# A transformer block on eight cores: the order of tiles and work at the start, at the middle and in the last output columns

## The edit

1. Last 512 output columns: the third and fourth quarter of w3 are taken together per tile, so tile after tile completes within them. The first 512 columns' sums are taken when these are scaled. The last two tiles of the second chunk are added to the residual on VectorE, not on GpSimd. Of the casts for the next chunk, those due with the last quarter stand on VectorE behind the scaling of the sixth tile.
2. First chunk of the first part: its nine tiles come in the order of three groups, so that six serve the first 8 q products; loads and transposes are reordered to match.
3. Between the parts: the second norm on ScalarE has its own place in the order (`wx`), projections 6 and 7 use other PSUM banks, and the transposes of tiles 4 to 7 come before the feed-forward steps 2 to 5.

```diff
@@ -33,7 +33,10 @@
             m = np.concatenate([128 * 9 + _rows_of_group(par), np.arange(1280, NKV)])
-        out += [3 * m + w for w in range(3)]
+        tiles = [3 * m + w for w in range(3)]
+        if c == 0:
+            tiles = [np.concatenate(tiles).reshape(9, 128)[i] for i in TILE0]
+        out += tiles
     out.append(np.array([0]))
@@ -77,6 +80,7 @@
       [(1728, 192, 0), (1920, 128, -1)]]
+TILE0 = [0, 1, 3, 4, 6, 7, 2, 5, 8]
 LAGA = 4
@@ -98,12 +102,12 @@
     q = lambda c: [("q", c, s, ot) for s in range(2) for ot in range(8)]
-    early = [("t", i) for i in range(9)]
-
-    t_after, i = [3, 5, 7, 8, 9, 11, 12, 13, 15], 9
+    early = [("t", i) for i in range(6)]
+
+    t_after, i = [1, 2, 4, 6, 7, 8, 10, 11, 13, 14, 15, 15], 6
     for n, it in enumerate(q(0)):
         early.append(it)
-        if n in t_after:
+        for _ in range(t_after.count(n)):
             early.append(("t", i))
@@ -144,10 +148,12 @@
         x2.insert(n, ("wn", r))
-    late += x2 + [("ldf", 1)] + s(63, 65) + [("wo", 2), ("wn", 2), ("wo", 3)] + s(65, 68) + [("wn", 3), ("ld",)]
-    late += [("wo", 4), ("cast", 28), ("xt", 2), ("wn", 4), ("wo", 5), ("cast", 29), ("xt", 3), ("wn", 5), ("wo", 6)]
-    late += [("cast", 30)]
+    late += x2 + [("ldf", 1)] + s(63, 65) + [("wo", 2), ("wn", 2), ("wo", 3)] + s(65, 68)
+    late += [("wx", 2), ("wn", 3), ("wx", 3), ("ld",)]
+    late += [("wo", 4), ("cast", 28), ("xt", 2), ("wn", 4), ("wx", 4), ("xt", 3), ("wo", 5), ("cast", 29), ("wn", 5)]
+    late += [("wx", 5), ("wo", 6), ("cast", 30)]
     for r in range(2):
+        late.insert(late.index(("wn", r)) + 1, ("wx", r))
         late.insert(late.index(("wo", r + 1)) - 1, ("xt", r))
@@ -162,7 +168,7 @@
 FIRST_LOADS = [(s[0], int(s[1:])) for s in
-               ("x0 x1 w0 x2 x3 w1 x4 x5 w2 x6 x7 w3 x8 x9 x10 x11 x12 w4 x13 x14 w5 x15 x16 w6 x17 w7 w8 w9 w10 "
+               ("x0 x1 w0 x2 w1 x3 w2 x4 w3 x5 x6 x7 x8 x9 x10 x11 x12 w4 x13 x14 x15 w5 x16 x17 w6 w7 w8 w9 w10 "
                 "w11 w12 w13 w14 w15 w16 w17 w18 w19 x18 w20 x19 w21 x20 w22 w23").split()]
@@ -187,7 +193,7 @@
 PIECES = 256
-WO_BANKS = {3: (3, 4), 4: (5, 6), 5: (3, 4), 6: (2, 7), 7: (5, 6)}
+WO_BANKS = {3: (3, 4), 4: (5, 6), 5: (3, 4), 6: (5, 6), 7: (7, 4)}
 W3_ORDER = [[0, 1, 2, 3, 4, 5, 6, 7], [4, 5, 6, 7, 0, 1, 2, 3]]
@@ -340,7 +346,7 @@
         chunk_of = lambda t: min(t // 9, 3)
-        xcols = lambda t: (t - T0[chunk_of(t)]) * 128
+        xcols = lambda t: (t - T0[chunk_of(t)] if t >= 9 else TILE0[t]) * 128
         lx_of = lambda t: t % 6 if t < 18 else t % 3
@@ -385,7 +391,8 @@
         mm_half = lambda ch, i: PIECES * ch + 64 + i + 1
-        mm_w3 = lambda ch, j, i: PIECES * ch + 192 + 8 * j + i + 1
+
+        mm_w3 = lambda ch, j, i: PIECES * ch + 192 + (8 * j + i if j < 6 else 48 + 2 * i + j - 6) + 1
@@ -604,7 +611,10 @@
                 t = 8 + W3_ORDER[1][i]
-                sy.wait_ge(s_ya, 8 + i + 1)
+                if i < 6:
+                    sy.wait_ge(s_ya, 8 + i + 1)
+                else:
+                    sy.wait_ge(s_yadd, i - 5)
                 sy.dma_start(y[t * 128:(t + 1) * 128, :], ysb[t - 8][:, :]).then_inc(s_yst[1], 16)
@@ -671,7 +681,7 @@
             for ch in range(2):
-                for i in range(8):
+                for i in range((8, 6)[ch]):
                     n, t = len(xr[ch]), W3_ORDER[1][i]
@@ -880,15 +890,19 @@
                                 ALU.mult).then_inc(s_yev, 1)
+                if f == 0:
+                    v.wait_ge(s_yev, 16 * ch + i + 1)
+                    if ch:
+                        v.wait_ge(s_yl, 8)
+                    ordered(v.bn_stats(yst[:, 12 * t:12 * t + 6], ysb[t][:, 0:512]))
                     v.wait_ge(s_yl, 8 * ch + i)
-                v.bn_stats(yst[:, 12 * i:12 * i + 6], ysb[t][:, 0:512])
-                ordered(v.bn_stats(yst[:, 12 * i + 6:12 * i + 12], ysb[t][:, 512:1024]))
-                ordered(v.bn_aggr(ymv[:, i:i + 9:8], yst[:, 12 * i:12 * i + 12]))
+                ordered(v.bn_stats(yst[:, 12 * t + 6:12 * t + 12], ysb[t][:, 512:1024]))
+                ordered(v.bn_aggr(ymv[:, i:i + 9:8], yst[:, 12 * t:12 * t + 12]))
                 v.tensor_scalar(ymv[:, 16 + i:17 + i], ymv[:, i:i + 1], -1.0, None, op0=ALU.mult).then_inc(s_yl, 1)
@@ -926,9 +940,9 @@
                 for j in range(8):
-                    for hs in (160 + 2 * j, 161 + 2 * j):
-                        for p in range(cast_end(NF * ch + hs - 1), cast_end(NF * ch + hs)):
-                            cast(p)
+                    late_casts = range(cast_end(NF * ch + 159 + 2 * j), cast_end(NF * ch + 161 + 2 * j))
+                    for p in late_casts if j < 7 else []:
+                        cast(p)
                     if j == 3:
@@ -937,6 +951,13 @@
                                 y_sums(1, i)
+                            for p in late_casts if i == 5 else []:
+                                cast(p)
+                        for i in range(6, 8) if ch else []:
+                            t = W3_ORDER[1][i]
+                            v.wait_ge(s_xr[1][i % 6], 32)
+                            v.wait_ge(s_yn, 8 + i + 1)
+                            v.tensor_tensor(ysb[t][:, :], ysb[t][:, :], xr[1][i % 6][:, :], ALU.add).then_inc(s_yadd, 1)
@@ -1064,7 +1085,7 @@
                     wo_rstd(0, it[1])
-                elif it[0] == "wn":
+                elif it[0] == "wx":
                     wo_norm(0, it[1])
@@ -1122,17 +1143,14 @@
                     if hs < 32:
-                        gate_silu(ch, 2 * hs)
-                        if ch == 0 and hs == 1:
-                            x2_evac(6, ptx[4])
-                        if ch == 0 and hs == 0:
-                            wo_norm(0, 6)
-                            wo_rstd(0, 7)
-                            x2_evac(4, ptx[4])
-                            wo_norm(0, 7)
-                        gate_silu(ch, 2 * hs + 1)
-                        if ch == 0 and hs < 2:
-                            x2_evac(5 + 2 * hs, ptx[7])
+                        for s in (2 * hs, 2 * hs + 1):
+                            if ch == 0 and 2 <= s < 6:
+                                x2_evac(s + 2, ptx[5 + s % 2])
+                            gate_silu(ch, s)
+                            if ch == 0 and s == 0:
+                                wo_norm(0, 6)
+                                wo_rstd(0, 7)
+                                wo_norm(0, 7)
                         if ch and hs == 4:
@@ -1223,11 +1241,8 @@
                     t.wait_ge(s_z, 4)
-                if direct and r == 6:
-                    for s in slot_out[-3:]:
-                        t.wait_ge(*s)
-                if direct and r == 7:
-                    t.wait_ge(s_z, 5)
+                if direct and r >= 6:
+                    t.wait_ge(s_z, r - 1)
                 if ch and r >= 2:
@@ -1296,7 +1311,7 @@
                     _, qn, g0 = QS[c][sub]
-                    t.wait_ge(s_tev1, T0[c] + 9 if c < 3 else 33)
+                    t.wait_ge(s_tev1, (6, 9)[sub] if c == 0 else T0[c] + 9 if c < 3 else 33)
                     if (c, sub, ot) == (0, 0, 0):
@@ -1426,13 +1441,12 @@
                                     project(0, 7, wo_ps(0, 7))
-                                    t.wait_ge(s_z, 6)
-                                    transpose_x2(4, ptx[4])
-                                    t.wait_ge(s_z, 7)
-                                if ch == 0 and 2 <= s < 5:
-                                    if s > 2:
-                                        t.wait_ge(s_txe, s + 2)
-                                    transpose_x2(s + 3, ptx[(7, 4)[s % 2]])
+                                if ch == 0 and 2 <= s < 6:
+                                    if s < 4:
+                                        t.wait_ge(s_z, 7)
+                                    else:
+                                        t.wait_ge(s_txe, s + 1)
+                                    transpose_x2(s + 2, ptx[5 + s % 2])
                                 if ch == 0 and s == 6:
@@ -1470,10 +1484,13 @@
                     if u >= 80:
-                        wt = ring[U % 3]
                         j = u - 80
-                        f, kq = divmod(j, 4)
-                        for i, tt in enumerate(W3_ORDER[f]):
+                        f = j // 4
+                        if j == 6:
+                            t.wait_ge(s_cast, POS[("f", 2 * U + 3)] + 1)
+                        for i, tt, kq in [(i, tt, j % 4) for i, tt in enumerate(W3_ORDER[f])] if j < 6 else \
+                                [(i, tt, kq) for i, tt in enumerate(W3_ORDER[1]) for kq in (2, 3)] if j == 6 else []:
+                            wt = ring[(U - j % 4 + kq) % 3]
                             if j == 0 and i == 0:
```

(4 more changed lines are left out.)

## What the kernel has to compute

```python
k_tmp = jnp.concatenate([x[:, :1, :], conv1d(x, Wconv, stride=3)], axis=1)   # 1366 keys
q, k, v = x @ Wq.T, k_tmp @ Wk.T, k_tmp @ Wv.T                               # 16 heads of 64
scores = q @ k.T * HD ** -0.5 + mask * -1e9
attn = (softmax(scores) @ v) @ Wo.T + bo          # of layernorm(x)
x = x + layernorm(attn)
h = silu(tlin(x, w1)) * tlin(x, w2)               # of layernorm(x); tlin = x @ w.T * s
h = gelu(tlin(h, h1)); h = gelu(tlin(h, h2))
x = x + layernorm(tlin(h, w3))
```

## The kernel as it stood

| what | before |
|---|---|
| device time, median of 3 runs | 3101.66 us (3099.31 to 3432.99) |
| the profiled execution: its time, and the span of its slowest core | 3095.29 us, 3093.7 us |
| spans of the eight cores | 3083.7 to 3093.7 us |
| granted TensorE clock, mean of the span | 0.985 to 0.989 of full speed |
| TensorE busy | 2947.7 us (95%) |
| VectorE, ScalarE, GpSimd busy | 1136.0 (37%), 1086.2 (35%), 180.1 us (6%) |
| a feed-forward weight piece (stage<-fw), median from issue to landing | 5.3 us |
| a stage<-fw load in the chain that ended last, at 1887.60 us | 8.46 us |
| cast of one piece on VectorE (line 715) | 1221 ns |

### Profiler output for the unedited kernel

The page is one execution under the profiler, slowest core; times in us unless marked ns, Lnnn a source line. Parts: engine busy times, 40 slices in busy tenths (PEclk is TensorE's granted clock), DMA queues, the critical chain, the costliest instruction groups (busy, mean ns, idle before and its releaser), DMA issues.

```text
span 3093.7 us, 42103 instructions; the slowest of 8 cores (3083.7 to 3093.7 us)
## 1 busy us (share of the span) xinstructions
PE 2947.7 (95%) x15503; PEld 1380.3 (45%) x15766; DVE 1136.0 (37%) x1715; ACT 1086.2 (35%) x1623; POOL 180.1 (6%) x244
## 2 busy tenths in 40 slices
PE   4889878999999999999999999999999999999997
PEld 3546433444444444444444444444444444444443
DVE  6255455555444444444333235331111111111123
ACT  4255545666555565566333203121001100001002
POOL 1222310000000000000000001100000000000002
PEclk9999989999999999999999999999999999999998
DMA  8855974666767667666665456543443434434352
GB/s 279 256 146 98 220 194 143 188 180 182 189 186 183 189 186 190 190 184 177 204 221 191 173 172 203 206 158 143 162 151 149 163 138 162 151 149 161 140 209 96
DMA packets 301721, 546.01 MB, mean 176 GB/s; under 512 B 223408, under 2 KB 231728, under 8 KB 252368
## 3 DMA queue, kind: packets, MB, share of 16 engines
q1 hardware_dynamic: 288768, 508.56, 52.9%
q0 software_dynamic: 12752, 34.75, 3.8%
HBM read 458.69 MB, written 32.11 MB: 159 GB/s over the span
## 4 chain that ended last, share of the span: by engine, by line
PE 88%; DMA 4%; DVE 3%; issue 2%; ACT 2%; SPq 0%; DVEq 0%; POOLq 0%; ACTq 0%
PE pf L1466 57%; PE pf L1445 13%; PE pf L1489 7%; DMA stage<-aw 2%; PE pr L1291 2%; PE ps_b L1368 1%; PE pf L1237 1%; PE po_b L1393 1%; DMA ptc<-pc 1%; PE pr L1335 1%; PE pr L1326 1%; PE pg L1282 1%; DVE att L780 1%; PE pr L1237 0%; DMA bo_f<-bo_r 0%
## 5 line engine op out<-in xcount | busy, mean ns | idle before, releaser
L1466 PE MATMUL pf<-hsl,ring 128*128 128x512 bf16 x4003 | 887.7, 379 | 6.0 <-issue 1.9
L1466 PE MATMUL pf<-csl,ring 128*128 128x512 bf16 x4007 | 885.6, 379 | 5.3 <-issue 1.1
L715 DVE CAST ring<-stage 128x2048 bf16<-128x2048 f32 x352 | 423.0, 1221 | 950.0 <-PE pf L1466 816.6
L1466 PEld LDWEIGHTS pf<-csl,ring 128*128 128x128 bf16 x4096 | 397.2, 98 | 484.5 <-issue 11.5
L1466 PEld LDWEIGHTS pf<-hsl,ring 128*128 128x128 bf16 x4096 | 395.5, 98 | 485.3 <-issue 17.0
L1445 PE MATMUL pf<-x2T,ring 128*128 128x512 bf16 x2002 | 445.8, 380 | 11.7 <-DVE hsl L870 8.7
L1445 PEld LDWEIGHTS pf<-x2T,ring 128*128 128x128 bf16 x2048 | 198.6, 98 | 245.7 <-issue 13.0
L1107 ACT ACTIVATE hsl<-pf,scales 128x512 bf16<-128x512 f32 x128 | 88.0, 688 | 463.0 <-PE pf L1466 462.4
L1107 ACT ACT_TABLE_LOAD x116 | 148.8, 1283 | 278.3 <-PE pf L1466 263.7
L1107 ACT ACTIVATE csl<-pf,scales 128x512 bf16<-128x512 f32 x128 | 88.0, 687 | 391.3 <-PE pf L1466 390.5
L1489 PE MATMUL pf<-ring,hsl 128*128 128x512 bf16 x1003 | 220.2, 379 | 1.1
(11 more groups left out here) (147 smaller groups left out, 1739.6 us busy)
## 6 DMA issues: line engine op xcount, KB each, us to landing
stage<-fw SPq DMA_DIRECT2D x352, 1024.0 KB, 5.3
stage<-aw SPq DMA_DIRECT2D x32, 1024.0 KB, 7.5
lx<-x_kv SPq DMA_DIRECT2D x33, 512.0 KB, 8.3
xresa<-x_own SPq DMA_DIRECT2D x8, 512.0 KB, 8.7
xp_d<-xresa POOLq DMA_DIRECT2D x8, 512.0 KB, 4.2
qb<-q_d SPq DMA_DIRECT2D x32, 128.0 KB, 4.2
xresb<-x_own SPq DMA_DIRECT2D x8, 512.0 KB, 7.9
xp_d<-xresb POOLq DMA_DIRECT2D x8, 512.0 KB, 4.0
```

Of the source, the lines that this page charges most:

```text
L715: v.tensor_copy(dst, stage[STAGE_OF[p]][:, :]).then_inc(s_cast, 1)
L1466: ins = t.matmul(pf[2 * (m % 2) + th][:, :], cut(wt, k, 128), src[:, k * 1024 + th * 512:k * 1024 + th * 512 + 512], start=(k == 0), stop= ...
```

## Timing with the edit

The edit hardly moved the run time (-0.44%).

The changed kernel takes 3086.74 us (median of 6 runs) against 3100.48 us of the kernel before, measured on the same chip. The ratio is 0.9956, with a 95% interval of 0.9938 to 0.9973: faster by 0.4%, within 2%. In two of the six executions of each kernel one die ran at a lower clock and the time was over 3400 us; these are in the two medians above and not in the ratio, without them the medians are 3083.6 and 3097.8 us, and all later comparisons of times leave such executions out.

The account below looks back on a forecast made before the run. TensorE, 99% busy in most feed-forward slices, bounds the kernel and its matmuls stay, so only four short stretches can move: -8.7 (end) - 5 (middle) - 3 (start) + 3 (seam) = -13.7, giving 3088 us, range 3079 to 3098.

Parts of the forecast that it names:

- The end: Behind the last matmul: two quarters per tile leave only the last tile's work, ending at 3085.0, a gain of 8.7 us.
- The first three sizes: Last tile after the last matmul: 2.0 us on VectorE, 2.5 on ScalarE, an add of about 1.2.
- the store at 5.1 us: Last tile's output store after its add, taken to last 5.1 us up to the end at 3085.0.
- The middle: Between attention and feed-forward: projection 6's 5.62 us wait for a transposed tile's copy goes; about 5 us come back.
- The proviso: Between attention and feed-forward: about 5 us come back unless the norm chain behind projection 6 takes some.
- The start: Before the first convolution, paced by weight loading: six tiles instead of nine before the first q product gain 3 us.
- The seam: Between the token chunks: load (5.3 us) and cast (1.2) against 7 us of TensorE work, a stall of about 3 us.

Follow-up runs that it names:

- The pairing alone: Kernel before with plain-copy DMAs, plus third and fourth w3 quarters together per tile and casts behind the sixth tile; 3082.01 us, ratio 0.9915 to the kernel before.
- the early sums alone: Kernel before with plain-copy DMAs, plus only the first 512 columns' sums taken when these are scaled; 3084.25 us, ratio 0.9932 to the kernel before.

## Review

### Why the prediction was right, and which terms of it were off

The forecast was 3088 us, by a sum of -13.7 us: 8.7 us gained at the end, 5 between attention and feed-forward, 3 at the start, 3 lost at the seam of the chunks. Measured were 3086.74 us and -13.7 us between the medians. The main cause of the gain is the shorter drain behind the last matmul: 19.5 us before and 9.1 us after, on each of the eight cores. Each part of the change was also run alone, in a kernel whose transposing DMAs are plain copies, against the same kernel without it: the mean over the cores fell by 10.9 us with the new end, fell by 4.0 with the new middle and rose by 0.5 with the new start, together -14.4. The agreement of the whole to a tenth is luck: the terms are off by up to 3 us, in both directions.

- **The end, forecast 8.7, measured 10.5: right mechanism, one size off.** The step was that TensorE outruns the engines behind it, and that with two quarters per tile only the last tile is left, for 2.0 us on VectorE, 2.5 on ScalarE, an add of 1.2 and a store of 5.1. With two quarters per tile a tile completes every 3.45 us (scaled at 3067.85 and 3071.30), more than the 2.1 to 2.4 us that VectorE, ScalarE or GpSimd need for one, so only the last tile is left when TensorE stops. The first three sizes came out at 2.1, 2.5 and 1.3 us. The pairing alone cut the drain from 19.5 to 12.9 us, the early sums alone to 17.6, both with the last adds on VectorE to 9.1. The size that was off is the store at 5.1 us: from the last add to the end of the span it was 2.9. Some 2.1 us of the 5.1 were not the store but a wait of SyncE at the very end of the program, 2.3 us where the last add runs on GpSimd and 0.2 us where it runs on VectorE. Moving two adds therefore gave 1.1 us (1.23 instead of 2.34 us for the add) and these 2.1 us, and one sum less for the last tile the remaining 0.6; the adds were not moved in a run by themselves.
- **The adds on VectorE.** In the Trainium skill, GPSIMD Engine Reference, Engine selection, an elementwise operation with two inputs is given to VectorE, with GpSimd about twice slower. The trace agrees: 1.23 us against 2.34 us for 128 x 1024 in float32. The 2.1 us at the end of the program are not in that section; they are what these runs show.
- **The middle, forecast 5, measured 3.4 (4.0 with the middle alone).** The step was that the output projection of tile 6 waits for a transposed tile's copy in banks that it need not use, and that this wait comes back. The wait, 5.2 to 5.6 us, did go. The proviso, that the chain of norms behind it takes some, came true: steps 2 and 3 of the feed-forward part now wait 1.8 and 5.6 to 6.0 us for VectorE's gate, where one wait of 3.9 us stood. The chain from the sums of tile 7 over ScalarE and back did not become shorter; TensorE only reached it sooner. On one core read in detail, waits shrank by 1.5 us in all, and 2.1 us came back because matmuls that had followed the wait at the half clock (8 in 3.57 us) ran at the full one (8 in 1.9 us).
- **The start, forecast 3, measured nothing.** The step was that loading weights sets when the first convolution ends, so that filling part of a gap in the loads gives its time back. The first q product did start 4.3 us earlier on the mean, and the gap in the loads moved with it: the share of time in which the DMA engines were busy was 0.60 from 50 to 60 us before, and after it was 0.52 from 40 to 50. Over the first 130 us of the slowest core it was 0.87 in both kernels, and the first k product started at 132.4 us on the mean instead of 131.7. The weight loads do set the pace there: in the chain that ended last, from 70 to 135 us on that core, they take 59.5% of the stretch before and 89.5% after. What was wrong is that the new order brings them in sooner. The step that failed was to count a filled gap as time saved without asking where the next one opens. On the same core the last of the first 18 tiles was transposed at 72.80 us, where it had been 73.29, after waits of 2.97 and 2.28 us; behind them the granted clock was 0.52 of full speed from 70 to 80 us, where it had been 1.00, and 128 q products took 18.5 us (17.1 to 18.7 on the eight cores) instead of 15.8 (on all eight). With the start alone the cores took 0.5 us more, which is none within the uncertainty.
- **The seam, forecast a loss of 3 us, measured none on the slowest core and 1.3 us on one of the other seven.** The step was that between the two chunks of tokens a weight piece is loaded (5.3 us) and cast (1.2 us) before VectorE's first gate, while TensorE has 7 us of work. The order of events was right, but its own sizes, with 0.75 us for the gate, leave a stall of some 0.3 us and not 3. On the slowest core the cast began 4.7 us after the load was issued, and the gate was done 0.5 us before TensorE wanted it. Where it began 6.0 to 7.3 us after, TensorE stalled for 0.9 to 2.2 us: on one core of the changed kernel, on three with the new end alone and on two with the pairing alone, and on none of the kernels with the old end. So the loss is real, depends on how long a load takes, and did not fall on the core that set the time here.

So two terms that promised too much (5 and 3) were made up for by two that promised too little (8.7, and the loss of 3 at the seam).

### What to carry to other kernels

Behind the last matmul nothing hides the output work of the last tiles, so let the last accumulations finish tile by tile, each at least as long after the one before as the slowest engine behind TensorE needs for a tile; here that was worth 6.6 of 10.5 us. Put the work of the last tile on the engine that does it fastest, and look at what the program waits for behind the last store. A gap in the transfers that is closed at one place counts only when the sum of gaps up to the next point at which the transfers are waited for has shrunk.

### What the runs showed of the hardware that was not expected

- With an add on GpSimd as its last work the program took 2.1 us more at its end than with one on VectorE (the last wait of SyncE is 2.3 against 0.2 us, on all cores of six kernels and of two), although the last store had already been waited for. Why is open.
- The cores of one execution differ by 10 us (before) and 14 us (after) at 450 us and by less afterwards: between the middle and the drain they took 2551.9 to 2554.0 us in the changed kernel, and 2552.3 to 2553.8 in the kernel before but for one core with 2557.8. In both, the core that was last at 450 us was also the slowest at the end.
- Waits of TensorE are paid twice where the clock falls behind them: with the start alone, the last two tiles were waited for by 2.90 and 2.32 us, and the 128 q products behind them took 17.7 us, against 15.8 on every core of the kernel before. What a wait costs in this way can also fall later: on the one core before whose matmuls behind a 4.1 us wait ran at full clock (15 in 3.40 us, where another core took 6.23 us for 16), the middle was 4 us shorter and the next stretch 4 us longer.
